# Gate inside the attention: preceding tiles and list rows counted on TensorE, centred gate weights, no score product

### What does this kernel compute?

```python
x = x + 0.5 * ffn(layernorm(x), gate_w, w1, w2, w3)
x = x + attn(layernorm(x), Wq, Wk, Wv, Wb, conv_q_w, conv_k_w, conv_v_w, rms_w, Wo)
x = x + 0.5 * ffn(layernorm(x), gate_w, w1, w2, w3)

# inside ffn, TOP_K = 2, E = 8:
logits = xf @ gate_w
scores = softmax(logits)
top_scores, top_idx = top_k(scores, TOP_K)
scale = zeros((T, E)).at[arange(T)[:, None], top_idx].set(top_scores)
xs = scale.T[:, :, None] * xf[None, :, :]
h = silu(einsum('etd,edh->eth', xs, w1)) * einsum('etd,edh->eth', xs, w3)
out = einsum('eth,ehd->etd', h, w2).sum(axis=0)
```

### Which lines change?

The sums over the tiles ahead in the group are no longer made by doubling on VectorE: TensorE adds tile j's `choice`, broadcast, to the places of all later tiles and of the total, in eight products of 28 to 224 columns. The rows of earlier groups (`ends`) go in by a product with the identity, so that the result is the row itself, and its last 28 columns are the new `ends`. VectorE multiplies this result by `choice` directly. The gate's weights are centred once (each column's mean taken away) so that the logits need only a scale. The scores take a maximum ahead of one product with the reciprocal instead of two products and then the maximum.

```diff
@@ -1089,7 +1089,6 @@
 
 
         gws = sb("gws", [P, KC, E])
-        colsum = sb("colsum", [P, E])
         before = sb("before", [P, P])
         ones = sb("ones", [P, P])
         rank, codes = kept.rank, kept.codes
@@ -1100,8 +1099,7 @@
         gboth = sb("gboth", [P, 2, GB])
         grstd, gshift = gboth[:, 0], gboth[:, 1]
         glg = sb("glg", [P, GB, E])
-        gscaled = sb("gscaled", [P, GB, E])
-        gcorr = sb("gcorr", [P, GB, E])
+        centred = sb("centred", [P, KC, E])
         gnormed = sb("gnormed", [P, GB, E])
         lmax = sb("lmax", [P, GB])
         lsub = sb("lsub", [P, GB, E + 1])
@@ -1115,13 +1113,11 @@
         others = sb("others", [P, GB, E])
         second = sb("second", [P, GB, E])
         ranked = sb("ranked", [P, GB, E])
-        picked, upto2, upto4, upto8 = (sb(n, [P, 2 * GB, PAIRS]) for n in ("picked", "upto2", "upto4", "upto8"))
-        choice = picked[:, GB:]
+        choice = sb("choice", [P, GB, PAIRS])
         lsum = sb("lsum", [P, GB])
-        scl = sb("scl", [P, 2, GB])
+        scl = sb("scl", [P, GB])
         order = sb("order", [P, 2, GB])
         ordered = sb("ordered", [P, 2, GB])
-        row = sb("row", [P, GB, PAIRS])
         chosen = sb("chosen", [P, GB, PAIRS])
         slot = sb("slot", [P, GB])
         slots = sb("slots", [P, GB], I32)
@@ -1180,9 +1176,9 @@
         o_v = dst.rearrange("(s n p) d -> n p s d", s=2, p=P)
         TERMS = [(0, 0), (0, 1), (1, 0)]
         SOLVE = 2 * SB - 4
-        ZEROED = 8
+        ZEROED = 4
         OUT = 5
-        NORM, PICK, ROWS, MADE = 4, 14, 5, 5
+        NORM, PICK, ROWS, MADE = 2, 11, 4, 5
         LAST = NS // 4 - 1
         SIZES = (3, 2, 3)
 
@@ -1191,9 +1187,7 @@
 
 
         def counts_of(n):
-            a, b = GB * PAIRS, (GB + 1) * PAIRS
-            place = fr[:, 0] if n >= LAST - 1 else sc[:, 1, DM:]
-            return place[:, 0:a], place[:, a:b]
+            return fr[:, 0, 0:(GB + 1) * PAIRS] if n >= LAST - 1 else sc[:, 1, DM:DM + (GB + 1) * PAIRS]
 
         def after(f):
             m, par, turn = f
@@ -1530,6 +1524,8 @@
 
             def gate_products(u, v):
                 m = u[0]
+                if isinstance(m, int) and m == 0:
+                    pe.wait_ge(colsum_ready, 1)
                 pe.wait_ge(gT_ready, m + 1)
                 wait(pe, glg_read, m)
                 if v and v[1] == 0:
@@ -1538,7 +1534,7 @@
                     for q in range(KC):
                         for c in range(2):
                             a = s * P + c * 64
-                            last = pe.matmul(sc[64 * c:64 * (c + 1), 1, s * E:(s + 1) * E], gT[:, q, a:a + 64], gws[:, q, :],
+                            last = pe.matmul(sc[64 * c:64 * (c + 1), 1, s * E:(s + 1) * E], gT[:, q, a:a + 64], centred[:, q, :],
                                              start=(s == 0 and q == 0), stop=(q == KC - 1), skip_group_check=True)
                 last.then_inc(glg_done, 1)
 
@@ -1547,15 +1543,17 @@
                 pe.wait_ge(gmask_ready, n + 1)
                 if n >= LAST - 1:
                     pe.wait_ge(vtok_ready, NS)
-                if n == LAST:
-                    pe.wait_ge(grow_part, ROWS * (n - 1) + 2)
-                each, total = counts_of(n)
-                pe.matmul(each, before[:], choice.rearrange("p j e -> p (j e)"),
+                wait(pe, grow_part, ROWS * (n - 1) + 2)
+                places = counts_of(n)
+                pe.matmul(places, ident[:], kept.ends[:, 1:PAIRS + 1].unsqueeze(1).broadcast_to([P, GB + 1, PAIRS]),
                           start=n >= LAST - 1, stop=False, skip_group_check=True)
-                pe.matmul(each, ones[:], upto8[:, GB - 1:2 * GB - 1].rearrange("p j e -> p (j e)"),
-                          start=False, stop=True, skip_group_check=True)
-                pe.matmul(total, ones[:], upto8[:, 2 * GB - 1],
-                          start=False, stop=True, skip_group_check=True).then_inc(gpos_done, 1)
+                pe.matmul(places[:, 0:GB * PAIRS], before[:], choice[:].rearrange("p j e -> p (j e)"),
+                          start=False, stop=False, skip_group_check=True)
+                for j in range(GB):
+                    last = pe.matmul(places[:, (j + 1) * PAIRS:], ones[:],
+                                     choice[:, j].unsqueeze(1).broadcast_to([P, GB - j, PAIRS]),
+                                     start=False, stop=(j == GB - 1), skip_group_check=True)
+                last.then_inc(gpos_done, 1)
 
             def state_in(st, v):
 
@@ -1899,11 +1897,7 @@
                                          grstd.rearrange("p (c s) -> p c s", s=2), ALU.mult, ALU.mult)\
                    .then_inc(gnorm_part, 1)
                 dve.wait_ge(glg_read, 4 * (n + 1))
-                dve.tensor_tensor(gscaled[:], glg[:], over(grstd), ALU.mult).then_inc(gnorm_part, 1)
-                dve.wait_ge(gnorm_part, NORM * n + 1)
-                dve.tensor_tensor(gcorr[:], over(gshift), of_tiles(colsum[:]), ALU.mult).then_inc(gnorm_part, 1)
-                dve.wait_ge(gnorm_part, NORM * n + 3)
-                dve.tensor_tensor(gnormed[:], gscaled[:], gcorr[:], ALU.add).then_inc(gnorm_part, 1)
+                dve.tensor_tensor(gnormed[:], glg[:], over(grstd), ALU.mult).then_inc(gnorm_part, 1)
 
             def gate_first(v):
 
@@ -1941,36 +1935,21 @@
                 dve.tensor_tensor(code[:], rank1, rank2, ALU.add).then_inc(gpick, 1)
                 dve.wait_ge(gpick, k + 11)
                 wait(dve, gpos_done, n)
-                dve.tensor_tensor(choice, codes[:].unsqueeze(1).broadcast_to([P, GB, PAIRS]), over(code[:], PAIRS),
-                                  ALU.is_equal).then_inc(gpick, 1)
-
-            def gate_sums(v):
-
-                n = v[0]
-                k = PICK * n
-                dve.wait_ge(gpick, k + 12)
-                dve.tensor_tensor(upto2[:, GB:], choice, picked[:, GB - 1:2 * GB - 1], ALU.add).then_inc(gpick, 1)
-                dve.wait_ge(gpick, k + 13)
-                dve.tensor_tensor(upto4[:, GB:], upto2[:, GB:], upto2[:, GB - 2:2 * GB - 2], ALU.add)\
-                   .then_inc(gpick, 1)
-                dve.wait_ge(gpick, k + 14)
-                dve.tensor_tensor(upto8[:, GB:], upto4[:, GB:], upto4[:, GB - 4:2 * GB - 4], ALU.add)\
-                   .then_inc(gmask_ready, 1)
+                dve.tensor_tensor(choice[:], codes[:].unsqueeze(1).broadcast_to([P, GB, PAIRS]), over(code[:], PAIRS),
+                                  ALU.is_equal).then_inc(gmask_ready, 1)
 
             def gate_scores(v):
                 n = v[0]
                 dve.wait_ge(gexp_ready, n + 1)
                 dve.tensor_scalar(lexp[:], ltanh[:], -1.0, 1.0, ALU.mult, ALU.add).then_inc(gscl_part, 1)
-                dve.wait_ge(gscl_part, 5 * n + 1)
+                dve.wait_ge(gscl_part, 4 * n + 1)
                 dve.reciprocal(lexp[:], lexp[:]).then_inc(gscl_part, 1)
-                dve.wait_ge(gscl_part, 5 * n + 2)
+                dve.wait_ge(gscl_part, 4 * n + 2)
                 dve.scalar_tensor_tensor(lexp[:], ltanh[:], 1.0, lexp[:], ALU.add, ALU.mult).then_inc(gscl_part, 1)
-                dve.wait_ge(gscl_part, 5 * n + 3)
+                dve.wait_ge(gscl_part, 4 * n + 3)
                 dve.tensor_reduce(lsum[:], lexp[:, :, 0:E], AX.X, ALU.add).then_inc(gscl_part, 1)
-                dve.wait_ge(gscl_part, 5 * n + 4)
-                dve.reciprocal(scl[:, 0], lsum[:]).then_inc(gscl_part, 1)
-                dve.wait_ge(gscl_part, 5 * n + 5)
-                dve.tensor_tensor(scl[:, 1], lexp[:, :, E], scl[:, 0], ALU.mult).then_inc(gscl_ready, 1)
+                dve.wait_ge(gscl_part, 4 * n + 4)
+                dve.reciprocal(scl[:], lsum[:]).then_inc(gscl_ready, 1)
 
             def gate_row_ends(v):
 
@@ -1984,36 +1963,34 @@
                                          ALU.mult, ALU.is_ge).then_inc(grow_made, 1)
                 dve.wait_ge(grow_made, k + 3)
                 dve.wait_ge(gscl_ready, n + 1)
-                dve.tensor_tensor(ordered[:], order[:], scl[:, 0:1].broadcast_to([P, 2, GB]), ALU.mult).then_inc(grow_made, 1)
+                dve.tensor_tensor(ordered[:], order[:], lexp[:, :, E].unsqueeze(1).broadcast_to([P, 2, GB]), ALU.max)\
+                   .then_inc(grow_made, 1)
                 dve.wait_ge(grow_made, k + 4)
-                dve.tensor_tensor(xg[:, :, DM + 3:], ordered[:].rearrange("p e j -> p j e"), over(scl[:, 1], 2),
-                                  ALU.max).then_inc(grow_made, 1)
+                dve.tensor_tensor(xg[:, :, DM + 3:], ordered[:].rearrange("p e j -> p j e"), over(scl[:], 2),
+                                  ALU.mult).then_inc(grow_made, 1)
 
             def gate_ends(v):
                 n = v[0]
-                each, total = counts_of(n)
-                ends = kept.ends[:, 1:PAIRS + 1]
+                places = counts_of(n)
                 dve.wait_ge(gpos_done, n + 1)
                 wait(dve, grow_part, ROWS * n)
```

(20 more changed lines are left out.)

### Where does the old version spend its time?

One profiled execution on the slowest core, in us unless ns is written; L12 is line 12 of the kernel. 1 busy time (PEld: TensorE's weight loads), 2 busy tenths in 40 slices (PEclk: granted clock), 3 DMA queues, 4 the chain that ended last, 5 costly groups with the idle time before them and its releaser, 6 DMA issues. The chain is left out here.

```text
span 1481.5 us, 48677 instructions
## 1 busy us (share of the span) xinstructions
PE 1331.0 (90%) x17442; PEld 1222.5 (83%) x17442; DVE 1099.7 (74%) x3249; ACT 888.9 (60%) x2096; POOL 794.3 (54%) x1485
## 2 busy tenths in 40 slices
PE   7757999999579999999999999999999738999997
PEld 7757999999467888888878888888888628999997
DVE  7984556555577888889999899998998455555554
ACT  4433666554356777767676777677675324555663
POOL 3662333334356556567767677676866550333334
PEclk9987999999799999999999999999999868999999
DMA  8833433330011121223222222223221353333320
GB/s 257 252 124 102 115 99 99 94 90 15 21 21 43 40 54 46 64 51 78 67 66 68 62 72 75 66 66 76 67 74 46 104 175 107 98 90 94 91 77 17
DMA packets 191382, 123.11 MB, mean 83 GB/s; under 512 B 101531, under 2 KB 182951, under 8 KB 191152
## 3 DMA queue, kind: packets, MB, share of 16 engines
q1 hardware_dynamic: 167200, 77.68, 21.2%
q0 software_dynamic: 14976, 33.93, 6.6%
q10 hardware_dynamic: 8976, 8.40, 1.9%
HBM read 69.71 MB, written 57.55 MB: 86 GB/s over the span
## 5 line engine op out<-in xcount | busy, mean ns | idle before, releaser
L503 PE MATMUL ffn_both<-ws,ffn_xhi 128*128 x1472 | 252.9, 283 | 0.0
L747 DVE SCALAR_TENSOR_TENSOR ffn_hid<-ffn_both,ffn_xb,ffn_sil 128x128 f32<-128x128 f32 x368 | 103.8, 344 | 199.4 <-ACT ffn_sil L879 194.3
L1748 DVE SCALAR_TENSOR_TENSOR raw_w<-attn_raw,taps,raw_w 128x256 f32<-128x256 f32 x576 | 240.6, 485 | 4.8 <-ACT raw_w L2161 4.7
L879 ACT ACTIVATE ffn_sil<-ffn_both,ffn_xb 128x128 f32<-128x128 f32 x368 | 104.9, 368 | 188.9 <-PE ffn_both L503 188.9
L503 PEld LDWEIGHTS ffn_both<-ws,ffn_xhi 128*128 128x128 f32 x1472 | 211.3, 191 | 0.1
L951 POOL DMA_INDIRECT out_dram<-ffn_xb,ffn_to x92 | 90.5, 983 | 166.8 <-PE ffn_both L503 112.4
L951 POOL DMA_INDIRECT x_after_first<-ffn_xb,ffn_to x92 | 90.5, 984 | 164.4 <-PE ffn_both L503 108.9
L2437 POOL TENSOR_TENSOR attn_inv<-attn_inv,attn_term 64x14 f32<-64x14 f32 (+6 forms) x448 | 138.2, 308 | 35.1
L527 PE MATMUL ffn_pos<-ws,ffn_hhi 128*128 x736 | 153.8, 292 | 2.0 <-DVE ffn_xb L760 2.0
L503 PE MATMUL ffn_both<-ws,ffn_xlo 128*128 x736 | 149.4, 285 | 0.0
L2434 POOL TENSOR_TENSOR attn_term<-attn_small,attn_inv 64x14 f32<-64x14 f32 (+6 forms) x448 | 125.4, 280 | 32.6
(11 more groups left out here) (342 smaller groups left out, 3535.7 us busy)
## 6 DMA issues: line engine op xcount, KB each, us to landing
ffn_xb<-listed_rows SPq DMA_DIRECT2D x184, 130.5 KB, 2.2
attn_xin<-x_after_first ACTq DMA_DIRECT2D x32, 256.0 KB, 2.7
attn_xres<-x_after_first SPq DMA_DIRECT2D x32, 256.0 KB
x_after_attention<-attn_xres SPq DMA_DIRECT2D x32, 256.0 KB, 2.4
attn_xg<-x_after_attention SPq DMA_DIRECT2D x32, 256.0 KB, 3.4
ffn_xb<-in_L_attn_x_dram SPq DMA_DIRECT2D x7, 1024.0 KB, 7.7
raw_w<-in_L_ffn_w_dram SPq DMA_DIRECT2D x8, 512.0 KB, 9.7
small_blocks<-raw_w SPq DMA_DIRECT2D x256, 8.0 KB
```

The source lines that it names most:

```text
L503: last = pe.matmul(hp[k % 2][:, j, e], (xhi, xlo)[b][:, k % 2, q, j * P:(j + 1) * P], ws[:, bass.ds(experts[2 * j + e], 1), a, q].rearrang ...
L747: last = dve.scalar_tensor_tensor(hid[:, k % 2, j, e], hp[k % 2][:, j, e, HF:], xw[k % NW][:, j, DM + 3 + e:DM + 4 + e], sil[:, j, e], ALU ...
L879: last = act.activation(sil[:, j, e], hp[k % 2][:, j, e, 0:HF], ACT.Silu, scale=xw[k % NW][:, j, DM + 3 + e:DM + 4 + e])
L1748: dve.scalar_tensor_tensor(acc[:, j, r], raw[:, j, r, :, tap:tap + P], taps[:, j, r, tap:tap + 1], acc[:, j, r], ALU.mult, ALU.add)\
```

### What were the times without the change?

| what | value |
|---|---|
| median of 3 runs | 1484.06 us (1482.85 to 1487.97) |
| the profiled execution | 1483.16 us, span 1481.5 us |
| TensorE busy | 1331.0 us (90%) |
| VectorE busy | 1099.7 us (74%) |
| ScalarE busy | 888.9 us (60%) |
| GpSimd busy | 794.3 us (54%) |

### What did the forecast say?

It took TensorE, 96.17% busy in the steady attention, as the limit where the counting runs: +4 to +7 us over seven groups, +1.5 at the end, up to 1 back at the start, about +5.5, so 1489.5 us, range 1480 to 1498.

### Faster or slower?

New time over old: 1.0083, so slower.

The changed kernel took 1496.61 us (median of 4 runs, 1490.97 to 1498.9) against 1483.45 us before: ratio 1.0083, 95% interval 1.0065 to 1.0101. Run again beside the kernel before on one chip it took 1492.9 us (10 runs, 1489.52 to 1496.58) against 1484.82 us (26 runs, 1477.76 to 1490.36): ratio 1.0052, interval 1.0032 to 1.0072. It is slower, by 8 us in the larger comparison and by 13 us in the smaller one. The runs of one and the same program spread over 6 to 14 us here, so the size of the loss is known less well than its sign. One further run of the kernel before took 1855.35 us at a mean granted clock of 0.645; it is in none of the ratios.

A forecast was written before the change was run, and what follows sets the result against it.

The forecast's parts named there:

- the sign: Whole kernel: slower by over 0.3% at chance 0.48, within 0.3% at 0.34, faster by over 0.3% at 0.18.
- TensorE's added time is on the path: Group's last step: TensorE has no idle row around the counting, so its 1.6 us more count in full.
- VectorE's 1.2 us in that step are worth nothing: Group's last step: the three removed sums, 1.2 us, fall where VectorE would wait for the transposes anyway.
- The step after it gets about 0.6 us shorter: Step after the counting: shorter VectorE work shrinks TensorE's waits of 0.34 and 0.72 us by about 0.6 us.
- The price of the counting: Counting on TensorE: 1484 columns at 0.38 us per 224, estimated 2.5 us, 1.6 us more with the gaps.
- The sum of the groups: Steady attention: +1.0 us a group over seven groups, +4 to +7 us with some slack found.
- The end of the attention: Products at about half speed: last counting grows some 3 us, VectorE saves 1.6 us, so +1.5 us.
- The start gives back up to 1 us: Start: fewer clears give back up to 1 us.
- The addition itself: Whole kernel: the terms for groups, end and start were summed to about +5.5 us.

### Why the prediction had the sign right and the size wrong

The main cause of the slower time is that the sums over the preceding tiles moved from VectorE, where they cost nothing in the steady steps, to TensorE, where each group pays for them in full. With the sums alone put back on VectorE the kernel took 1481.36 us, 11.5 us less than the changed kernel's 1492.9 us and slightly less than the kernel before (ratio 0.9978, interval 0.9959 to 0.9996). The counting on TensorE got 1.52 us shorter by that, and the step that holds it got 1.52 us shorter too (25.89 to 24.37 us).

Point by point:

- **TensorE's added time is on the path: right.** The counting stands ahead of the transposes with which the next step begins, in a stretch without a wait of TensorE. The attention has 32 steps, 0 to 31, marked in the traces by a VectorE operation that comes once in each. The step that holds a counting took 23.92 to 24.40 us before (five of the six) and 25.89 us after (four of the six). With about 1.8 us of products that nothing reads put into this place of the kernel before, and its gate unchanged, the time rose by 10 us (ratio 1.0058, interval 1.0032 to 1.0084).
- **VectorE's 1.2 us in that step are worth nothing, as it would wait there anyway: right.** Its wait ahead of the sum of squares, for ScalarE and behind it TensorE, grew from 0.87 to 2.06 us. With three additions of the same size put back beside the counting, the wait was 0.88 us again, and the step stayed at 25.9 us.
- **The step after it gets about 0.6 us shorter, out of TensorE's two waits for VectorE: right in kind, 0.42 us in size.** It went from 24.46 to 24.04 us, and the waits from 0.34 and 0.72 us to 0.29 and 0.55 us. With the sums back on VectorE the step is 24.04 us too, so it comes from the other parts of the change.
- **The price of the counting, 2.5 us by its columns, was too small: this step failed.** The forecast took the added products at the pace of a 224-column one, 0.38 us for 224 columns. The counting took 2.95 us against 0.99 us, so it added 1.96 us and not 1.6. Eight products of 28 to 224 columns, 1008 in all, started within 2.13 us (827.26 to 829.39); at 0.38 us per 224 columns they would take 1.71 us. Short products don't get cheaper in proportion: the mean record of the forms with 84, 56 and 28 columns is 264, 264 and 262 ns, flat, and the 28-column product before already took 0.23 us from start to start (828.85 to 829.08), where its columns alone make 0.05 us. With at least 0.23 us for each product the eight come to 2.16 us, an estimate from these two rows. Each product comes with two loads of 128 columns. For the shortest products these loads start 0.11 us apart (828.94, 829.05 and 829.16 us), while one load's own record is 0.19 us long, so that the records overlap. The Trainium skill, page "TensorE: Matmul & The Clock Gate", section "LDWEIGHTS (loading the stationary operand)", gives a weight load of 128 columns as 128 / 1.2, or 107 ns. The two loads of a product would be 0.21 us by it, an estimate by this page; the loads' starts, 0.11 us apart, and the product's 0.23 us agree, and the length of a load's record (0.19 us) does not. That the loads set the least time of a product is inferred from this; no run varied them.
- **The sum of the groups, +1.0 us for each of seven, +4 to +7 us with some slack taken off, was too low: this term was mis-sized.** Only six groups are counted in the steady steps. In the profiled executions steps 8 to 31 grew by 7.53 us (9.18 us in a second trace of the changed kernel). The six steps that hold a counting grew by 9.77 us, and the five that follow one shrank by 2.45 us. The first of the six was already long before, 26.52 us, in a stretch with a mean clock of 0.91. From there on the five groups grew by 8.09 us, 1.6 us each and not 1.0. The longest of the six steps (26.89 us, and 28.99 us in the second trace, where the 20 us from 1100 us have a mean clock of 0.91) stands at the end of the steady part.
- **The end of the attention, +1.5 us (the last counting +3, VectorE's part -1.6): right for the last group.** Its path from its marks to the rows went from 5.47 to 7.05 us, +1.58: the counting +3.5, VectorE's part -1.9. The whole stretch grew by 1.95 us (3.6 us in the second trace). Nearly all the rest (0.34 us, and 1.6 us in the second trace) came ahead of the last group's marks. The group before it is counted in this stretch too, and its path went from 11.72 to 12.65 us (13.56 in the second trace); whether that delays the last group's marks wasn't shown.
- **The start gives back up to 1 us, by fewer clears: not shown.** In the profiled executions step 7 comes 2.16 us earlier (543.02 against 545.18 us), and the clears left out were 0.97 us of VectorE's time. But two other traces without these clears have that step at 544.54 and 546.60 us, and one with the clears back has it at 545.55 us, so that the traces differ there by more than the clears.
- **The addition itself is off by half a us.** The terms (+4 to +7, +1.5, -1) make +6 us in the middle, and the forecast took +5.5.

The +5.5 us forecast stand against +7.7 us between the two profiled spans, +8 us in the medians of the larger comparison and +13 us in those of the first. The traces show how the first 8 us come about. How much more it is in other runs goes with TensorE's mean granted clock: the changed kernel's first trace had 0.961, the kernel before's 0.957. The changed kernel's second trace had 0.957 as well, and its span was 10.7 us longer than the kernel before's. The first four runs of the changed kernel took 1490.97, 1494.84, 1498.38 and 1498.9 us at mean clocks of 0.961, 0.957, 0.953 and 0.955. What sets the clock of a run was not found.

The counting in the last group, in us, by the timeline of TensorE and VectorE; first the kernel before, then the changed one:

```profile
1208.32 1.11 PE L1553 MATMUL attn_fr<-attn_picked,attn_before 128*128 128x224 f32 x2 [6.38 <-DVE attn_upto L1957]
1209.22 0.95 PE L1555 MATMUL attn_fr<-attn_upto,attn_ones 128*128 128x224 f32 x2
1209.97 0.47 PE L1557 MATMUL attn_fr<-attn_upto,attn_ones 128*128 128x28 f32 x2
```

```profile
1212.74 1.21 PE L1548 MATMUL attn_fr<-ends,ident 128*128 128x252 f32 x2 [4.72 <-DVE attn_choice L1938]
1213.74 0.95 PE L1550 MATMUL attn_fr<-attn_choice,attn_before 128*128 128x224 f32 x2
1214.49 3.98 PE L1553 MATMUL attn_fr<-attn_choice,attn_ones 128*128 128x224 f32 x16
1218.50 0.39 DVE L1977 TENSOR_TENSOR attn_chosen<-attn_fr,attn_choice 128x224 f32<-128x224 f32 x1 [3.65 <-PE attn_fr L1553]
```

Here TensorE comes out of a wait of several us, a 224-column product takes 0.75 us from start to start instead of 0.38, the pace of the lower of its two clock levels (1.2 GHz; the granted clock is 0.50 from 1208 to 1211 us before and from 1213 to 1217 us after), and VectorE has nothing left to do: it waits 3.65 us for the counting. The added products cost about twice as much in this place, +3.5 us against +1.96 us, and the VectorE work left out is a gain here, 1.9 us, where it was worth nothing in the steady steps.

### What carries over to other kernels?

A step can go by one engine in one place and by another further on, though one is 96% and the other 91% busy on average; before work is moved, look at the wait next behind it on the engine that loses it, and at what stands behind it on the engine that gets it. If the first wait is for something else (here 0.87 us, for ScalarE behind TensorE), the removed work only makes it longer. Price many small products with the start-to-start time of the smallest one in the trace as the least for each, not by their columns alone. And compare runs at like mean clock before a few us are put down to a change.

### What did the runs show of the hardware?

- A product of 28 columns with a fresh weight load of 128 columns took 0.23 us from start to start (two records), and those of 84, 56 and 28 columns had the same mean record, 262 to 264 ns, though the first has three times the columns of the last.
- Filler products (their result is read by nothing) that cover a wait make TensorE look busy where it isn't the limit. With four of them gone, the same place showed a wait of 1.51 us for VectorE. The Trainium skill, page "Trainium Kernel Development and Optimization", section "Performance Expectations", calls matmul busy time a bad measure of how near a kernel is to its roofline, because matmuls are pipelined. This case's trace gives one more reason: the fillers are in TensorE's 97.09% of busy time.
- Runs of one program on one chip spread over 12.6 us (1477.76 to 1490.36 us, 26 runs of the kernel before), while the steps in the middle of the attention repeat to 0.1 us in most cases. The spread goes with the mean granted clock: 1477.76 to 1483.83 us at 0.957 or more, 1486.72 to 1490.36 us at 0.951 or less.
